# A sparsemax threshold's correction: one sum over the full row first, and the whole Newton loop only behind it

## The chip, the cores and the metric

The kernel runs on one core of a Trainium2 chip. The metric is device microseconds of one execution. Of the kernel before, three runs were timed (the median counts), and one more execution was profiled; every row below is of that one.

## What is computed

One transformer block on x of (8, 512, 128) float32: attention with 16 heads of width 8, layer norm, a mixture of eight experts with two chosen and one shared, layer norm. The attention's weights are no softmax but a sparsemax of each causal row of scores:

```python
def sparsemax_lastdim(z):
    z_sorted = jnp.flip(jnp.sort(z, axis=-1), axis=-1)
    cs = jnp.cumsum(z_sorted, axis=-1)
    rho = jnp.arange(1, d + 1, dtype=z.dtype)
    support = 1.0 + rho * z_sorted > cs
    k = jnp.maximum(jnp.sum(support, axis=-1, keepdims=True), 1)
    tau = (take_along_axis(cs, k - 1) - 1.0) / k
    return jnp.maximum(z - tau, 0.0)
...
att = jnp.einsum('bhqd,bhkd->bhqk', q, k) * (1.0 / math.sqrt(hd))
att = jnp.where(causal[None, None], att, -jnp.inf)
att = sparsemax_lastdim(att)
```

Each row so has a threshold tau for which the values above it, less tau, sum to one. The inputs are drawn from a fixed seed.

## The kernel before

Eight batches of 512 positions are worked one behind the other. A batch has 64 tiles of scores: 16 heads by four blocks of 128 queries, each against the 128, 256, 384 or 512 keys that causality leaves. A list of items, made once by a planner (`Order`, `schedule`, with a cost in microseconds for each kind of item), sets the order on every engine; an engine takes from that list the kinds it has a part in and works them strictly in turn. So PE goes through `count_short`, `fix`, `turn_tau`, the experts of an earlier batch with the next batch's scores between them, and then the attention (`transposed`, `times_v`), and DVE through `flags`, `fix`, and the next batch's `scores`. SP issues all DMAs.

**Thresholds.** PE makes a tile of scores in PSUM (L727, L729). DVE takes the eight largest of each of four interleaved chunks of the keys (three for the first 128; L994). When all 64 tiles are through, `thresholds` merges the chunks to the 16 largest of a row, takes their prefix sums (L1032), and from them tau for all rows at once (L1036). That is right unless a row has more values above tau than were kept. `short` (L1042) marks a row where the eighth of some chunk, or the sixteenth of all, is above tau. PE sums the marks of a tile (`count_short`, L736), and `flags` (L1048 to L1057) writes a list of the tiles in which any row is marked.

**Correction.** `fix` on PE and on DVE run the same loop over that list (`flagged_tiles`); where nothing is listed a branch jumps over it. Code for the loop stands twice in each batch: for up to eight listed tiles, and for the case of more. For one tile, PE makes its scores again, now for all 512 keys, in the bank `misc` (L747, L749). DVE then takes Newton steps on the 128 thresholds: the sum over the row of what lies above tau (L1063, with an accumulator), the count of it (L1065, the same), and tau plus (sum - 1) / count (L1068 to L1071). `FEW` = 3 steps are written out. Then `fix_open` (L1082) marks the rows whose sum in the third step was over 1 + `CLOSE` (3e-6), PE counts them (L753), DVE reads the count into a register (L1085, L1087), and if it isn't zero 21 more steps run in a loop. The copy at L1091 puts tau back. PE waits for the tried steps, and for the last tile's end before it makes the next one's scores.

Behind the last tile DVE negates all thresholds (L1097); PE turns them (L760), ACT and POOL split them in three bfloat16 parts (L894 to L898, L606, L608), and a DMA puts these as three more rows under the queries, so that the attention's products come out with tau taken off. PE's first `transposed` of the batch waits for them.

Of the kernel before, what the change touches and what calls it, by code (L numbers as in the profile page):

```python
# [7 lines left out]
ALU = mybir.AluOpType  # L8
# [30 lines left out]
EPS = 1e-5  # L39
SBANKS = 3  # L40
NEWTON = 24
FEW = 3
CLOSE = 3e-6
JOBS = 40
SCALE = 1.0 / float(HD) ** 0.5
# [222 lines left out]
def program(nc, x, w_attn, b_attn, w_proj, b_proj, router_w, expert_bias, w1, w2, w3, sw1, sw2, sw3, out):  # L268
# [13 lines left out]
    with ctx:  # L282
        def sb(name, shape, dt=F32):
            return ctx.enter_context(nc.sbuf_tensor(name, shape, dt))

        def ps(name):
            return ctx.enter_context(nc.psum_tensor(name, [P, T], F32))
# [9 lines left out]
        zeros = sb("zeros", [P, T], BF16)  # L297
# [41 lines left out]
        fix_tau = sb("fix_tau", [P, 1])  # L339
        fix_sum = sb("fix_sum", [P, 2])  # L340
        fix_over = sb("fix_over", [P, T], BF16)
        fix_over2 = sb("fix_over2", [P, T], BF16)
        fix_open = sb("fix_open", [P, 1], BF16)
# [38 lines left out]
        misc = ps("misc")  # L382
# [100 lines left out]
        def take_turn(eng, sem):  # L483


            eng.wait_ge(sem, 1)
            eng.sem_clear(sem)
# [481 lines left out]
        def _(dve):  # L969
# [91 lines left out]
            def newton_step():  # L1061

                nc.vector.scalar_tensor_tensor(out=fix_over[:], in0=misc[:], scalar=fix_tau[:, 0:1], in1=zeros[:],  # L1063
                                               op0=ALU.subtract, op1=ALU.max, accum_out=fix_sum[:, 0:1])
                nc.vector.tensor_scalar(fix_over2[:], misc[:], fix_tau[:, 0:1], 0.0,  # L1065
                                        ALU.is_gt, ALU.add, accum_out=fix_sum[:, 1:2])
                dve.drain()
                nc.vector.reciprocal(fix_sum[:, 1:2], fix_sum[:, 1:2])  # L1068
                nc.vector.tensor_scalar(fix_sum[:, 0:1], fix_sum[:, 0:1], 1.0, None, ALU.subtract)
                dve.drain()  # L1070
                nc.vector.scalar_tensor_tensor(out=fix_tau[:], in0=fix_sum[:, 0:1], scalar=fix_sum[:, 1:2],  # L1071
                                               in1=fix_tau[:], op0=ALU.mult, op1=ALU.add)
                dve.drain()

            def fix(r):
                nc.vector.tensor_copy(fix_tau[:], tau[:, bass.ds(r, 1)])
                take_turn(dve, fix_scores)
                dve.drain()
                for _ in range(FEW):
                    newton_step()  # L1080

                nc.vector.tensor_scalar(fix_open[:], fix_sum[:, 0:1], CLOSE, None, ALU.is_gt  # L1082
                                        ).then_inc(fix_tried, 1)
                take_turn(dve, fix_counted)
                nc.vector.tensor_copy(open_i[:], y_ps[0:1, 0:1])  # L1085
                dve.drain()
                still = dve.value_load(open_i[0:1, 0:1], min_val=0, max_val=P)  # L1087
                with dve.If(still):
                    with dve.Fori(0, NEWTON - FEW):
                        newton_step()  # L1090
                nc.vector.tensor_copy(tau[:, bass.ds(r, 1)], fix_tau[:]).then_inc(fix_done, 1)  # L1091
                dve.drain()

            def fix_thresholds(b):

                flagged_tiles(dve, fix)
                nc.vector.tensor_scalar(neg_tau[:], tau[:], -1.0, None, ALU.mult).then_inc(tau_final, 1)  # L1097
# [109 lines left out]
```

## Time and profile before

| | us |
|---|---|
| median of three runs | 868.15 |
| lowest, highest | 867.82, 869.67 |
| the profiled execution, its own time | 866.58 |
| its span, first to last instruction | 864.6 |

| engine | busy us | share of the span | instructions |
|---|---|---|---|
| PE (matmul) | 619.3 | 72% | 3780 |
| PE's weight loads | 357.1 | 41% | 3781 |
| DVE | 641.6 | 74% | 2613 |
| ACT | 374.0 | 43% | 817 |
| POOL | 404.0 | 47% | 555 |

The mean granted clock of PE was 0.863 of full speed; it has two levels, 0.50 (1.2 GHz) and 1.00 (2.4 GHz). A grouped line gives the line in the kernel, engine, operation, output and inputs, shapes and the count, then busy time and the mean of one, then the idle time of the engine just before these instructions and what ended it. "issue" there is idle time in which the engine waited for nothing that the profile shows. A line of the timeline gives start and duration in us, and in brackets the idle time before. An operation with an accumulator shows as two instructions, itself and `DVE_READ_ACCUMULATOR`.

### The profile page before, as it was taken

How to read it: one execution, taken by the hardware profiler on the slowest of the kernel's cores; microseconds unless marked ns; L12 is line 12 of the kernel's file. 1: busy time of each engine (PE TensorE's matmuls, PEld its weight loads, DVE VectorE, ACT ScalarE, POOL GpSimd, SP SyncE). 2: the span in 40 equal slices, each digit the busy share in tenths (PEclk: the TensorE clock that was granted, in tenths of full speed). 3: DMA queues.
4: the chain of work that ended last, by engine and by line, in shares of the span. 5: the costliest groups of instructions: out<-in, count | busy, mean ns of one | idle time of the engine just before them, and what ended most of it. 6: DMA issues, size and time to landing. Idle time of an engine off the chain costs nothing. (4 is left out here: it accounts for less than half of the span.)

```text
span 864.6 us, 12890 instructions
## 1 busy us (share of the span) xinstructions
PE 619.3 (72%) x3780; PEld 357.1 (41%) x3781; DVE 641.6 (74%) x2613; ACT 374.0 (43%) x817; POOL 404.0 (47%) x555
## 2 busy tenths in 40 slices
PE   3572089259774997779778977897727986799575
PEld 1330044125343643554356435643415444456264
DVE  7499778986895789868987889689966989332132
ACT  2200037115631575347534753475303742476543
POOL 4200024222464535964488448844835329844233
PEclk9855559757988899999899989999967989989878
DMA  6320000210230003200230023002300020020020
GB/s 177 103 77 0 0 18 12 93 34 13 99 109 1 16 26 127 81 16 26 105 103 16 26 99 109 16 14 100 109 0 16 14 99 1 16 111 0 1 111 12
DMA packets 41629, 45.53 MB, mean 53 GB/s; under 512 B 4560, under 2 KB 39504, under 8 KB 39504
## 3 DMA queue, kind: packets, MB, share of 16 engines
q1 hardware_dynamic: 41552, 44.65, 15.4%
q8 instruction: 31, 0.51, 0.2%
q14 instruction: 46, 0.38, 0.1%
HBM read 23.14 MB, written 2.23 MB: 29 GB/s over the span
## 5 line engine op out<-in xcount | busy, mean ns | idle before, releaser
L994 DVE MAX8 top<-s_ps 128x8 f32<-128x64 f32 (+4 forms) x1920 | 312.3, 235 | 79.1 <-PE s_ps L729 77.6
L910 ACT ACTIVATE p_t<-t_ps 128x512 f32<-128x512 f32 x320 | 181.0, 596 | 84.6 <-PE t_ps L775 80.1
L727 PE MATMUL s_ps<-k_st,q_st 72*128 72x128 bf16 (+3 forms) x512 | 154.3, 343 | 29.5 <-DVE top L994 14.9
L638 POOL TENSOR_SCALAR_AFFINE_SELECT p_t<-p_t 128x512 f32<-128x512 f32 x128 | 98.0, 780 | 146.8 <-ACT p_t L910 141.6
L775 PE MATMUL t_ps<-q_st,k_st 75*128 75x384 bf16 (+3 forms) x512 | 122.6, 315 | 13.1 <-ACT p_t L910 10.2
L681 POOL TENSOR_TENSOR hid<-hid,gate 128x256 f32<-128x256 f32 x128 | 108.1, 845 | 43.5 <-DVE hid L1175 23.6
L667 POOL TENSOR_TENSOR hid<-silu,lin 128x256 f32<-128x256 f32 x108 | 102.8, 953 | 47.3 <-ACT lin L938 46.8
L729 PE MATMUL s_ps<-mask_q,ident 128*128 128x128 bf16 x512 | 115.7, 243 | 0.0
L788 PE MATMUL y_ps<-p_t,v_pad 128*32 128x512 f32 (+3 forms) x1024 | 97.4, 483 | 17.9 <-POOL p_t L638 17.9
L727 PEld LDWEIGHTS s_ps<-k_st,q_st 72*128 72x128 bf16 x512 | 53.3, 105 | 120.2 <-DVE top L994 82.1
L845 PE MATMUL t_ps<-hid,wd 128*128 128x256 f32 x216 | 72.3, 417 | 41.6 <-POOL hid L681 39.7
L775 PEld LDWEIGHTS t_ps<-q_st,k_st 75*128 75x128 bf16 x512 | 44.0, 102 | 55.0 <-ACT p_t L910 35.0
L845 PEld LDWEIGHTS t_ps<-hid,wd 128*128 128x128 f32 x216 | 36.5, 193 | 66.9 <-POOL hid L681 60.8
L894 ACT COPY tau_t<-misc 64x128 f32<-64x128 f32 x8 | 2.1, 258 | 136.7 <-PE misc L760 136.7
L729 PEld LDWEIGHTS s_ps<-mask_q,ident 128*128 128x128 bf16 x512 | 55.5, 108 | 10.4 <-issue 3.5
L937 ACT ACTIVATE silu<-work 128x256 f32<-128x256 f32 x54 | 20.7, 383 | 72.1 <-PE work L837 42.4
L788 PEld LDWEIGHTS y_ps<-p_t,v_pad 128*32 128x32 f32 x1024 | 25.5, 115 | 61.9 <-issue 39.7
L606 POOL TENSOR_TENSOR tau_rest<-tau_t,tau_parts 64x128 f32<-64x128 f32 x8 | 3.4, 421 | 101.1 <-ACT tau_parts L896 101.1
L1175 DVE TENSOR_TENSOR hid<-silu,lin 128x256 f32<-128x256 f32 x36 | 16.0, 444 | 46.3 <-ACT lin L938 44.9
L937 ACT ACTIVATE silu<-t_ps 128x256 f32<-128x256 f32 x54 | 20.7, 383 | 63.1 <-POOL hid L681 36.5
L595 POOL TENSOR_TENSOR rest<-rest,parts 128x512 f32<-128x512 f32 x16 | 18.5, 1155 | 50.2 <-ACT parts L876 50.2
L1012 DVE TENSOR_TENSOR m_b<-m_a 128x1024 f32<-128x1024 f32 (+1 forms) x32 | 39.3, 1229 | 0.0
(149 smaller groups left out, 1022.1 us busy)
## 6 DMA issues: line engine op xcount, KB each, us to landing
gate<-gates_t SPq DMA_DIRECT2D x16, 1024.0 KB, 5.6
q_st<-parts SPq DMA_DIRECT2D x72, 128.0 KB
k_st<-parts SPq DMA_DIRECT2D x72, 128.0 KB
x_in<-in_L_attn_x SPq DMA_DIRECT2D x8, 256.0 KB, 2.6
x_res<-in_L_attn_x SPq DMA_DIRECT2D x8, 256.0 KB, 2.8
out<-f_summed SPq DMA_DIRECT2D x8, 256.0 KB, 2.2
wu<-in_L_ffn_w SPq DMA_DIRECT2D x1, 512.0 KB, 5.4
wv<-in_L_ffn_w SPq DMA_DIRECT2D x1, 512.0 KB, 6.3
```

The costliest lines, as they stand in the source:

```text
L638: last = nc.gpsimd.affine_select(out=on_diagonal, in_=on_diagonal, compare_op=ALU.is_ge, fill=0.0, base=0, pattern=[[0, 4], [1, P]], chann ...
L667: product = nc.gpsimd.tensor_tensor(h[:], silu[j % 2][:], lin[j % 2][:], ALU.mult)
L681: nc.gpsimd.tensor_tensor(h3, h3, gate[half][:, :, k - 1, :], ALU.mult).then_inc(hid_ready, 1)
L727: nc.tensor.matmul(bank[:, 0:w], q_st[p][0:KROWS, h * T + qt * P:h * T + qt * P + P], k_st[p][0:KROWS, h * T:h * T + w], start=True, stop= ...
L729: nc.tensor.matmul(bank[:, w - P:w], ident16[:], mask_q[:, T - P:T], start=False, stop=True).then_inc(s_ready, 1)
L775: last = nc.tensor.matmul(bank[:, col:col + w], k_st[p][0:KTAU, h * T + kt * P:h * T + kt * P + P], q_st[p][0:KTAU, h * T + kt * P:h * T + ...
L788: last = nc.tensor.matmul(y_ps[32 * j:32 * j + 32, kt * P:T], v_pad[:, kt, 4 * j + g, :], p_t[blk][:, j, at:at + w], start=(g == 0 and blk ...
L845: nc.tensor.matmul(o_ps[:, half * HALF:(half + 1) * HALF], wd[:, k, :], hid[j % (LAG + 1)][:], start=k == 0, stop=k == NJ - 1).then_inc(do ...
L910: nc.scalar.activation(dst, src, ACT.Relu).then_inc(p_ready, 1)
L937: nc.scalar.activation(silu[j % 2][:], bank[:, 0:HALF], ACT.Silu).then_inc(up_act, 1)
L994: last = nc.vector.max(top[:, r, k, :], s_ps[(b.n * ROWSETS + r) % SBANKS][:, k:w:count])
L1012: link(nc.vector.tensor_tensor(d[:, :, 1, :], s[:, :, 0, :], s[:, :, 1, :], ALU.min))
```

## The change

`FEW` goes. `fix` on DVE takes one sum over the full row at the threshold as it was found, and tests it against 1 + `CLOSE`; all 24 steps run in the loop if a row is over it, and none otherwise. `newton_step` is as it was, and so are PE's part and the planner's cost of an item.

```diff
-FEW = 3
...
                 nc.vector.tensor_copy(fix_tau[:], tau[:, bass.ds(r, 1)])
                 take_turn(dve, fix_scores)
                 dve.drain()
-                for _ in range(FEW):
-                    newton_step()
-
-                nc.vector.tensor_scalar(fix_open[:], fix_sum[:, 0:1], CLOSE, None, ALU.is_gt
+
+                nc.vector.scalar_tensor_tensor(out=fix_over[:], in0=misc[:], scalar=fix_tau[:, 0:1], in1=zeros[:],
+                                               op0=ALU.subtract, op1=ALU.max, accum_out=fix_sum[:, 0:1])
+                dve.drain()
+                nc.vector.tensor_scalar(fix_open[:], fix_sum[:, 0:1], 1.0 + CLOSE, None, ALU.is_gt
                                         ).then_inc(fix_tried, 1)
                 take_turn(dve, fix_counted)
                 nc.vector.tensor_copy(open_i[:], y_ps[0:1, 0:1])
                 dve.drain()
                 still = dve.value_load(open_i[0:1, 0:1], min_val=0, max_val=P)
                 with dve.If(still):
-                    with dve.Fori(0, NEWTON - FEW):
+                    with dve.Fori(0, NEWTON):
                         newton_step()
```

## Rows read from the trace of the kernel before

**Rows 1.** Grouped lines of DVE: line, operation, shapes, count, busy, mean ns, idle.

```profile
L1063 DVE SCALAR_TENSOR_TENSOR fix_over<-misc,fix_tau,zeros 128x512 bf16<-128x512 f32 x12 | 9.0, 750 | 4.6 <-PE misc L749 4.0
L1065 DVE TENSOR_SCALAR_CACHE_REDUCE fix_over<-misc,fix_tau 128x512 bf16<-128x512 f32 x12 | 8.9, 746 | 0.0
...
L1097 DVE TENSOR_SCALAR neg_tau<-tau 128x64 f32<-128x64 f32 x8 | 2.1, 258 | 8.5 <-issue 8.5
...
L1091 DVE COPY tau<-fix_tau 128x1 f32 x4 | 0.6, 154 | 4.0 <-issue 4.0
```

**Rows 2.** Timeline of DVE, third batch's tile: start, duration, instruction, idle before.

```profile
270.77 0.75 DVE L1063 SCALAR_TENSOR_TENSOR fix_over<-misc,fix_tau,zeros 128x512 bf16<-128x512 f32 x1 [1.27 <-PE misc L749]
271.45 0.08 DVE L1063 DVE_READ_ACCUMULATOR fix_over<-misc,fix_tau,zeros 128x1 f32 x1
...
272.12 0.08 DVE L1065 DVE_READ_ACCUMULATOR fix_over<-misc,fix_tau 128x1 f32 x1
272.28 0.16 DVE L1068 RECIPROCAL fix_sum<-fix_sum 128x1 f32<-128x1 f32 x1
...
272.87 0.75 DVE L1063 SCALAR_TENSOR_TENSOR fix_over<-misc,fix_tau,zeros 128x512 bf16<-128x512 f32 x1
...
277.04 0.16 DVE L1082 TENSOR_SCALAR fix_open<-fix_sum 128x1 bf16<-128x1 f32 x1
277.65 0.15 DVE L1085 CAST open_i<-y_ps 1x1 int32<-1x1 f32 x1 [0.46 <-PE y_ps L753]
279.05 0.15 DVE L1091 COPY tau<-fix_tau 128x1 f32 x1 [1.25 <-issue]
280.31 0.20 DVE L1097 TENSOR_SCALAR neg_tau<-tau 128x64 f32<-128x64 f32 x1 [1.10 <-issue]
```

**Rows 3.** Timeline of DVE: first sum and open test, first and seventh batch.

```profile
98.91 0.75 DVE L1063 SCALAR_TENSOR_TENSOR fix_over<-misc,fix_tau,zeros 128x512 bf16<-128x512 f32 x1 [1.43 <-PE misc L749]
...
105.55 0.16 DVE L1082 TENSOR_SCALAR fix_open<-fix_sum 128x1 bf16<-128x1 f32 x1
...
633.80 0.75 DVE L1063 SCALAR_TENSOR_TENSOR fix_over<-misc,fix_tau,zeros 128x512 bf16<-128x512 f32 x1 [1.11 <-PE misc L749]
...
640.07 0.16 DVE L1082 TENSOR_SCALAR fix_open<-fix_sum 128x1 bf16<-128x1 f32 x1
...
643.52 0.75 DVE L1063 SCALAR_TENSOR_TENSOR fix_over<-misc,fix_tau,zeros 128x512 bf16<-128x512 f32 x1 [0.16 <-PE misc L749]
...
649.78 0.16 DVE L1082 TENSOR_SCALAR fix_open<-fix_sum 128x1 bf16<-128x1 f32 x1
```

**Rows 4.** Stretches: length, busy of PE, PEld, DVE, ACT, POOL, clock, DMA, GB/s.

```profile
98.00:109.00 11.00, 1.12 (x5) 0.38 (x5) 6.24 (x25) 0.00 (x0) 0.00 (x0) 0.50 0.00 1
268.00:280.00 12.00, 0.90 (x3) 0.27 (x3) 6.80 (x30) 0.00 (x0) 2.84 (x5) 0.69 0.01 2
632.00:653.00 21.00, 2.13 (x7) 0.61 (x8) 12.59 (x51) 0.00 (x0) 2.10 (x4) 0.56 0.00 1
280.56:286.00 5.44, 5.44 (x17) 4.00 (x18) 1.88 (x11) 1.36 (x5) 2.29 (x4) 0.50 0.05 13
652.95:658.00 5.05, 5.05 (x16) 3.70 (x17) 1.61 (x10) 1.36 (x5) 2.29 (x4) 0.50 0.04 10
```

**Rows 5.** Timeline of POOL and ACT beside the third batch's tile.

```profile
270.36 0.72 POOL L681 TENSOR_TENSOR hid<-hid,gate 128x256 f32<-128x256 f32 x1
...
281.02 0.26 ACT L894 COPY tau_t<-misc 64x128 f32<-64x128 f32 x1 [13.45 <-PE misc L760]
```

**Rows 6.** Timeline of DVE, the negation in four batches without a flagged tile.

```profile
182.45 0.20 DVE L1097 TENSOR_SCALAR neg_tau<-tau 128x64 f32<-128x64 f32 x1 [1.66 <-issue]
...
370.30 0.70 DVE L1097 TENSOR_SCALAR neg_tau<-tau 128x64 f32<-128x64 f32 x1 [1.70 <-issue]
...
458.78 0.20 DVE L1097 TENSOR_SCALAR neg_tau<-tau 128x64 f32<-128x64 f32 x1 [0.28 <-issue]
...
743.45 0.19 DVE L1097 TENSOR_SCALAR neg_tau<-tau 128x64 f32<-128x64 f32 x1 [1.22 <-issue]
```

## Prediction, made before the changed kernel ran

> **What bounds the kernel now.** The page's shares come first: no engine is busy for more than three quarters of the span, so a few microseconds on one engine count only where nothing else runs. Next the grouped lines of DVE [rows 1]. The full-row sum of the Newton step (L1063) and its count (L1065) ran 12 times each, the copy that ends a flagged tile's correction (L1091) 4 times. 12 / 4 = 3: four tiles were flagged in the whole run, each ran exactly the three written-out steps, and the loop of 21 more ran for none. So the change has four places to act in.
>
> The timeline shows where they lie: one tile in the first batch, one in the third, two in the seventh [rows 2, 3]. In the third batch the first sum starts at 270.77, the second step at 272.87, the test that asks whether a row is open (L1082) at 277.04, the tile ends at 279.05, and the negated thresholds (L1097) leave at 280.31. Who works beside it? By the stretches around the tiles [rows 4], PE is busy for 1.12 of 11, 0.90 of 12 and 2.13 of 21 us, ACT for 0.00 in all three, and the DMA engines show a share of 0.00, 0.01 and 0.00. POOL has 2.84 and 2.10 us of work in the last two. In the third batch that ends with the row at 270.36 plus 0.72, thus at 271.08, and ACT sits idle for 13.45 us until the thresholds come [rows 5]. The reader is to see one engine in a chain and four that stand behind it: what DVE saves here is not covered by anything.
>
> **The change, part by part.** Removed per flagged tile: all from the first sum to the open test. The stretches are read off as start minus start [rows 2, 3]: 105.55 - 98.91 = 6.64 us in the first batch; 277.04 - 270.77 = 6.27 in the third; 640.07 - 633.80 = 6.27 and 649.78 - 643.52 = 6.26 in the seventh. Together 25.44.
>
> Added per tile: one sum of the same form on the same tiles, its accumulator read, a drain, the same test with another constant. No row has to be borrowed: in the third batch the accumulator read starts 271.45 - 270.77 = 0.68 after the sum, and behind the last accumulator read of a step the next small instruction starts, drain included, 272.28 - 272.12 = 0.16 later [rows 2]. 0.84 us a tile, 3.36 for four.
>
> Net: 25.44 - 3.36 = **22.1 us** off DVE, 5.80 in the first batch and 5.43 in each of the other tiles. The scores that PE makes for a tile, PE's count of open rows, DVE's read of it (277.65), the jump past the loop and the copy at 279.05 stay as they are. The order in which the planner issues the work stays too, as its cost for a correction is untouched.
>
> Does the chain behind keep the 22.1? In the third batch the thresholds would leave at 280.31 - 5.43 = 274.88, and POOL, the last to finish, has been done since 271.08: 3.8 us in hand, so the shift is whole. In the seventh they move by twice as much, but the stretch is longer too. From there the trip of the thresholds (PE, ACT, POOL, one DMA) and everything queued on PE behind it start earlier by the same amount, and no transfer is in flight that could come late. What is late next is the same trip as before.
>
> **Whether a row is open** is a question of data; the trace does not show it. Before, the test looks at the sum that the third step measured, after two corrections. Now it looks at the sum for the uncorrected threshold. A flag says only that the last of the eight kept values of some chunk lies above the threshold, so that a ninth may be missing. I worked the scores, the kept values, the thresholds and the flags out from the reference's own inputs in float32: the flagged tiles are one each in the first and third batch and two in the seventh, which is what the trace has. In all four the flagged row has lost nothing; the largest excess of any of their 512 rows over a sum of one is 1.2e-6, and 1.7e-6 with the last place of queries and keys varied. The limit is 3e-6. So I take it that the loop runs for none.
>
> **Costs that the trace bounds but does not fix.** PE's clock: after the wait PE works for 5.44 and 5.05 us at a granted 0.50, the lower of its two levels, having stood nearly idle during the correction [rows 4]. If it came back at once, half of 10.5 us would be saved, 5.2; if it took twice as long, 5.2 would be lost. I take 0, as the rise follows the work that resumes, and keep the ends.
>
> The jump past the correction in batches without a flag: DVE stands before the negation for 0.28 us in one batch, and for 1.66, 1.70 and 1.22 in three others, with nothing to wait for [rows 6]; all eight batches together have 8.5 us of it, 1.06 each in the mean [rows 1]. The change takes two of the three written-out steps, and most of the third, out of both copies of the correction in every batch, so every later instruction of DVE lies elsewhere. Eight jumps at 0.28 would save 8.5 - 2.2 = 6.3; eight at 1.70 would cost 13.6 - 8.5 = 5.1. I take 0: rows of both kinds stand beside each other, and nothing in them says which a batch will get.
>
> The Trainium skill's Runtime: NRT & Kernel Launch, Instruction fetch mechanics, says that a taken branch whose target lies outside the two blocks of instructions held by the engine must wait for a fetch. By that rule a shorter jump leaves the blocks less often and the rows near 1.7 would turn into rows near 0.28. No run here shows yet which it is; the rows of both sizes for one jump agree with it.
>
> **Sum.** The profiled execution took 866.58 us, a span of 864.6 and 2.0 around it. 866.58 - 22.1 = 844.5. The median of the three runs shown, 868.15, is 1.6 above that execution; 868.15 - 22.1 = **846.0**, which I give, as a median of runs is what will be compared.
>
> **The rivals.**
> *A row is open.* One mechanism on the other side: rounding on the chip, unlike float32 as I worked it, puts one row's first sum over 1 + 3e-6, and the tile then runs all 24 steps. A step costs 272.87 - 270.77 = 2.10 us [rows 2], so 24 cost 50.4, plus a branch a pass, between nothing and the 1.25 us that DVE idles past the loop (279.05 back to 277.80): up to 30. A tile gains 5.5 closed and loses some 45 open; with four tiles the first open one decides. One open: 846.0 + 50.4 = 896, up to 926; all four: 1048 or more. For it: three steps would hide a rough first sum, as each step corrects towards what it measures. Against it: the third step's sums were within 3e-6 for all rows of four tiles, which a coarse accumulation would hardly give, and the worked excess leaves almost a factor of two.
>
> *The jumps get cheap.* The three dear jumps of rows 6 fall to 0.28: 1.66 + 1.70 + 1.22 - 0.84 = 3.7 more, 842.3. For it: the stretch to jump over shrinks in every batch. Against it: it also moves by a different amount in each batch, so a cheap one may turn dear.
>
> *The clock gives part back.* PE resumes earlier in the same spell of idleness, and its return to the upper level comes no earlier than before: in each of the two later places PE then works up to 5.4 (third batch) and 10.9 us (seventh) longer at half speed. For this to hold in full the rise would have to be tied to the time and not to the work; half of the third batch's 5.4 and as much in the seventh give 5.4 back: 851.4. For it: in both stretches PE is busy for all of the time at 0.50, so it is the bound there. Against it: the two stretches are nearly equal (5.44 and 5.05) behind idle spells of different length.
>
> **How the numbers follow.** Chances: 0.75 for 846.0, 0.10 for the cheap jumps, 0.10 for the clock, 0.05 for an open row. Without the last, the bounds of clock and jumps, which will not all fall on one side, and the 1.5 us by which runs differ give 840.5 to 851.5. The open row is left out, with the far ends of both bounds. About 0.2% (1.7 us) is what a measurement of this kernel can tell from no change. Every case but the open row is faster by far more than that: 0.94 faster, 0.05 slower, and 0.01 for losses that add up to the whole gain.
>
> **What the profile after would show.** Right: four full-row sums, no count of L1065's kind at all, and a stretch from sum to test of 0.84 in each tile; thresholds that leave 5.4 us sooner after PE's scores; the same idle time in PE's wait for them, less 22. Wrong: counts in multiples of 24 (an open row); four sums and a total gain under 15 (then look at PE's clock behind each tile first, and at the idle time before the negation in the five batches without a flag).

## The result

The changed kernel took 841.3 us (median of 4 runs, 839.22 to 845.32), the kernel before 867.99 (4 runs, 865.44 to 869.67). The ratio is 0.9701 with a 95% interval of 0.9656 to 0.9745: 26.7 us faster by the medians, between 22 and 30 by the interval. The forecast was 846.0 in 840.5 to 851.5, so the result lies 0.8 us inside the lower end of the range. The profiled execution took 839.22 us, its span is 837.2, and the mean granted clock is 0.876 against 0.863.

The grouped lines of DVE in the changed kernel; line numbers are one lower up to the edit, and the same from the test (L1082) on:

```profile
L1097 DVE TENSOR_SCALAR neg_tau<-tau 128x64 f32<-128x64 f32 x8 | 1.6, 196 | 5.7 <-issue 4.8 <-DVE list_i L1056 0.9
...
L1079 DVE SCALAR_TENSOR_TENSOR fix_over<-misc,fix_tau,zeros 128x512 bf16<-128x512 f32 x4 | 3.0, 751 | 4.1 <-remote 4.1
...
L1091 DVE COPY tau<-fix_tau 128x1 f32 x4 | 0.6, 154 | 4.0 <-issue 4.0
```

Against [rows 1]: the sum now runs 4 times in place of 12, the count of L1065's kind is gone, and the loop ran for no tile. Two things stand beside that. The idle time behind the loop (L1091) is unchanged at 4.0 us, but the idle time before the negation (L1097, where `neg_tau` is made) has fallen from 8.5 to 5.7, though the change touches no instruction there.

The timeline of DVE for the third batch's tile, answering to [rows 2]:

```profile
266.81 0.75 DVE L1079 SCALAR_TENSOR_TENSOR fix_over<-misc,fix_tau,zeros 128x512 bf16<-128x512 f32 x1 [1.24 <-remote]
267.48 0.08 DVE L1079 DVE_READ_ACCUMULATOR fix_over<-misc,fix_tau,zeros 128x1 f32 x1
267.64 0.16 DVE L1082 TENSOR_SCALAR fix_open<-fix_sum 128x1 bf16<-128x1 f32 x1
268.26 0.15 DVE L1085 CAST open_i<-y_ps 1x1 int32<-1x1 f32 x1 [0.46 <-PE y_ps L752]
269.31 0.15 DVE L1091 COPY tau<-fix_tau 128x1 f32 x1 [0.90 <-issue]
270.94 0.20 DVE L1097 TENSOR_SCALAR neg_tau<-tau 128x64 f32<-128x64 f32 x1 [1.48 <-issue]
```

From sum to test it is 267.64 - 266.81 = 0.83 us, where the forecast had 0.84.

The negation in the five batches without a flagged tile, of which those of the second, fourth, fifth and eighth answer to [rows 6]:

```profile
176.65 0.20 DVE L1097 TENSOR_SCALAR neg_tau<-tau 128x64 f32<-128x64 f32 x1 [0.30 <-issue]
...
358.22 0.20 DVE L1097 TENSOR_SCALAR neg_tau<-tau 128x64 f32<-128x64 f32 x1 [0.29 <-issue]
...
444.88 0.20 DVE L1097 TENSOR_SCALAR neg_tau<-tau 128x64 f32<-128x64 f32 x1 [0.26 <-issue]
...
531.29 0.20 DVE L1097 TENSOR_SCALAR neg_tau<-tau 128x64 f32<-128x64 f32 x1 [0.32 <-issue]
...
714.94 0.20 DVE L1097 TENSOR_SCALAR neg_tau<-tau 128x64 f32<-128x64 f32 x1 [0.88 <-DVE list_i L1056]
```

Below, "jump" is short for this branch past a correction that has nothing to do; it is called dear where DVE idles for 0.88 us or more and cheap where it idles for 0.43 or less. Two of the three dear jumps of before have become cheap and the third shorter: 1.66, 1.70 and 1.22 in the second, fourth and eighth batch became 0.30, 0.29 and 0.88. In the third batch, which has a flagged tile, the idle time rose from 1.10 to 1.48.

PE's clock behind the tiles, by stretches of 2 us (length, PE busy, granted clock, DMA share, GB/s):

```profile
272.00:274.00 2.00, 2.00 (x7) 0.50 0.00 0
274.00:276.00 2.00, 2.00 (x12) 0.76 0.10 24
276.00:278.00 2.00, 2.00 (x13) 1.00 0.47 132
...
626.00:628.00 2.00, 0.74 (x3) 0.50 0.03 8
628.00:630.00 2.00, 2.00 (x7) 0.51 0.00 0
630.00:632.00 2.00, 2.00 (x14) 1.00 0.09 20
```

PE's work resumes behind the negations at 270.94 and 627.01. It then stays at the lower level for some 4 us in the third batch and 3 in the seventh, where [rows 4] had over 5 in both.

To see where the time went, each batch is measured from one start of the reduction that makes tau (L1036 before, L1035 now) to the next one's. Three such starts before, for the third, fourth and fifth batch:

```profile
257.83 1.22 DVE L1036 TENSOR_REDUCE tau<-m_b 128x64 f32<-128x1024 f32 x1
...
358.49 1.22 DVE L1036 TENSOR_REDUCE tau<-m_b 128x64 f32<-128x1024 f32 x1
...
447.01 1.22 DVE L1036 TENSOR_REDUCE tau<-m_b 128x64 f32<-128x1024 f32 x1
```

and the same three in the changed kernel:

```profile
253.91 1.22 DVE L1035 TENSOR_REDUCE tau<-m_b 128x64 f32<-128x1024 f32 x1
...
348.63 1.22 DVE L1035 TENSOR_REDUCE tau<-m_b 128x64 f32<-128x1024 f32 x1
...
433.11 1.22 DVE L1035 TENSOR_REDUCE tau<-m_b 128x64 f32<-128x1024 f32 x1
```

The third batch's stretch goes from 358.49 - 257.83 = 100.66 to 94.72 us, the fourth's from 88.52 to 84.48. The fourth has no flagged tile. All seven stretches, for the kernels of the experiments too, each from its one profiled execution (f marks a batch with flagged tiles):

| us | 1 f | 2 | 3 f | 4 | 5 | 6 | 7 ff | 1 + 3 + 7 |
|---|---|---|---|---|---|---|---|---|
| before | 82.7 | 83.7 | 100.7 | 88.5 | 88.8 | 85.9 | 110.7 | 294.0 |
| changed | 79.6 | 84.0 | 94.7 | 84.5 | 87.1 | 86.8 | 97.4 | 271.7 |
| after_again | 79.8 | 84.1 | 93.4 | 87.2 | 86.8 | 86.0 | 100.3 | 273.4 |
| long_jump | 78.0 | 85.8 | 93.9 | 91.4 | 85.1 | 92.2 | 97.9 | 269.8 |
| long_exact | 79.8 | 83.7 | 93.7 | 92.2 | 86.0 | 85.6 | 99.5 | 273.0 |
| short_jump | 83.0 | 84.3 | 100.4 | 85.1 | 86.7 | 87.7 | 110.6 | 294.0 |
| three_in_loop | 83.3 | 84.1 | 100.6 | 85.7 | 86.3 | 86.8 | 110.5 | 294.4 |
| few6 | 89.6 | 84.3 | 107.1 | 85.1 | 86.7 | 91.5 | 123.9 | 320.6 |
| stall_4th | 79.7 | 84.1 | 94.8 | 88.2 | 86.4 | 86.7 | 97.7 | 272.2 |
| stall_2nd | 79.8 | 85.3 | 93.2 | 86.4 | 86.7 | 85.1 | 101.3 | 274.3 |
| after_short | 79.9 | 84.2 | 93.5 | 87.1 | 86.8 | 86.0 | 100.4 | 273.7 |
| limit_2e6 | 77.1 | 84.0 | 94.7 | 84.4 | 87.1 | 86.7 | 97.4 | 269.2 |
| no_correction | 73.1 | 83.9 | 86.8 | 86.0 | 85.8 | 86.3 | 88.6 | 248.5 |

The last column adds the unrounded stretches. The flagged batches together gave 294.04 - 271.68 = 22.4 us, the fourth 4.0 (1.4 in the second profile of the same kernel, after_again), and the rest of the 27.4 us of span is small and of both signs.

### The profile page after: what moved, and what is told of

It is laid out like the page before. It is cut to its first block and busy times, and to the rows that moved or that the text cites. A ratio compares the mean times of both kernels' runs of the same rounds, so it can differ in the third digit from the quotient of the medians.

```text
span 837.2 us, 12778 instructions
## 1 busy us (share of the span) xinstructions
PE 613.8 (73%) x3776; PEld 354.9 (42%) x3781; DVE 622.1 (74%) x2537; ACT 374.3 (45%) x817; POOL 403.5 (48%) x555
## 5 line engine op out<-in xcount | busy, mean ns | idle before, releaser
L909 ACT ACTIVATE p_t<-t_ps 128x512 f32<-128x512 f32 x320 | 181.1, 596 | 85.8 <-PE t_ps L774 81.2
L726 PE MATMUL s_ps<-k_st,q_st 72*128 72x128 bf16 (+3 forms) x512 | 152.5, 339 | 31.2 <-DVE top L993 15.7
L774 PE MATMUL t_ps<-q_st,k_st 75*128 75x384 bf16 (+3 forms) x512 | 123.5, 316 | 13.3 <-ACT p_t L909 10.5
L680 POOL TENSOR_TENSOR hid<-hid,gate 128x256 f32<-128x256 f32 x128 | 109.9, 859 | 44.0 <-DVE hid L1175 23.7
L666 POOL TENSOR_TENSOR hid<-silu,lin 128x256 f32<-128x256 f32 x108 | 100.5, 931 | 43.5 <-ACT lin L937 42.8
L787 PE MATMUL y_ps<-p_t,v_pad 128*32 128x512 f32 (+3 forms) x1024 | 95.4, 471 | 18.5 <-POOL p_t L637 18.4
L1175 DVE TENSOR_TENSOR hid<-silu,lin 128x256 f32<-128x256 f32 x36 | 15.8, 440 | 46.8 <-ACT lin L937 44.0
```

Of the source, the lines that this page charges most:

```text
L666: product = nc.gpsimd.tensor_tensor(h[:], silu[j % 2][:], lin[j % 2][:], ALU.mult)
L680: nc.gpsimd.tensor_tensor(h3, h3, gate[half][:, :, k - 1, :], ALU.mult).then_inc(hid_ready, 1)
L726: nc.tensor.matmul(bank[:, 0:w], q_st[p][0:KROWS, h * T + qt * P:h * T + qt * P + P], k_st[p][0:KROWS, h * T:h * T + w], start=True, stop= ...
L774: last = nc.tensor.matmul(bank[:, col:col + w], k_st[p][0:KTAU, h * T + kt * P:h * T + kt * P + P], q_st[p][0:KTAU, h * T + kt * P:h * T + ...
L787: last = nc.tensor.matmul(y_ps[32 * j:32 * j + 32, kt * P:T], v_pad[:, kt, 4 * j + g, :], p_t[blk][:, j, at:at + w], start=(g == 0 and blk ...
L909: nc.scalar.activation(dst, src, ACT.Relu).then_inc(p_ready, 1)
```

## The experiments

The theory on trial (A) was that the gain is 22 us of Newton steps, about 3 us of jumps that became cheap because DVE's later instructions lie elsewhere, and a little of PE's clock. The rival (B) was that only the steps count and the rest of the 26.7 is chance.

**The changed kernel again** (after_again), with no edit.

> The changed kernel once more, timed against the one before in five rounds. Theory A (the gain is 22.1 us of Newton steps plus about 3 us of jumps that became cheap plus 1 to 2 us of PE's lower clock that came back sooner): 26 to 28 us faster, ratio near 0.969; the five negations without a flagged tile stand idle for about 0.3 us in four and 0.9 in one, as in the first profile. Rival B (the first comparison was lucky by 4 us, the gain is the 22.1 of the steps): 22 us faster, ratio near 0.9745.

842.45 us (6 runs) against 867.42, ratio 0.9707 (0.9657 to 0.9757): 25.4 us. The idle times before the negation came out again as 0.29, 0.29, 0.26, 0.32 and 0.88. They belong to the program and not to the run. The times favour A, but the interval reaches down to 21 us, so times alone don't exclude B.

**The code put back without the work** (long_jump and long_exact). In the changed kernel, inside the branch that is not taken:

```diff
                 with dve.If(still):
-                    with dve.Fori(0, NEWTON):
+                    for _ in range(2):
+                        newton_step()
+                    for _ in range(6):
+                        dve.drain()
+                    with dve.Fori(0, NEWTON - 2):
                         newton_step()
```

> The changed kernel with 22 instructions of DVE put back in each copy of the correction, in the branch that is not taken (two steps and six drains ahead of the loop), so that every later instruction of DVE lies where it lay before the change; the output is not touched. Theory A: the dear jumps come back, 1.66, 1.70 and 1.22 us before the negation in the second, fourth and eighth batch, and the time is 3 us above the changed kernel's, near 844. Rival B (where the code lies does not matter): the idle times stay near 0.3 and the time is that of the changed kernel within 1 us.

850.45 us, ratio 0.9788 (0.9747 to 0.9828), 8 us above the 842.45 of the changed kernel timed beside it. The idle time before the negations rose to 11.5 us: 2.05, 2.27, 0.28, 2.01 and 1.22 in the five batches. The sixth batch's:

```profile
539.58 0.43 DVE L1101 TENSOR_SCALAR neg_tau<-tau 128x64 f32<-128x64 f32 x1 [2.01 <-issue]
```

Rival B, by which the idle times would have stayed, is out, but the sizes were not those of before. The expectation was wrong in one point: an accumulator's read is an instruction too, so each copy was one short, two a batch, and the later code did not lie where it had. With a seventh drain it does:

> As the run before with the instructions put back, but with one more drain in each copy, since an accumulator's read is an instruction of its own and the earlier edit came out one short per copy: 30 of DVE's instructions went from a copy, 30 stand there now in the branch that is not taken. Every later instruction now lies exactly where it lay in the kernel before. If the place alone decides a jump's cost: idle times before the negation as in the kernel before, 1.66, 1.70, 0.28, 0.29 and 1.22 us in the five batches without a flagged tile, sum 8.5, time near 846 (22.1 us below the kernel before plus what PE's clock gives). If what was executed just ahead of the jump counts too: dear jumps in other batches, as in the earlier run (2.05, 2.27, 0.28, 2.01), and 848 to 851.

848.35 us, ratio 0.9779 (0.9740 to 0.9818). The timeline of DVE, the five negations:

```profile
181.35 0.20 DVE L1101 TENSOR_SCALAR neg_tau<-tau 128x64 f32<-128x64 f32 x1 [1.62 <-issue]
...
363.85 0.65 DVE L1101 TENSOR_SCALAR neg_tau<-tau 128x64 f32<-128x64 f32 x1 [1.76 <-issue]
...
452.96 0.20 DVE L1101 TENSOR_SCALAR neg_tau<-tau 128x64 f32<-128x64 f32 x1 [0.27 <-issue]
...
539.08 0.20 DVE L1101 TENSOR_SCALAR neg_tau<-tau 128x64 f32<-128x64 f32 x1 [0.43 <-issue]
...
724.72 0.20 DVE L1101 TENSOR_SCALAR neg_tau<-tau 128x64 f32<-128x64 f32 x1 [1.22 <-issue]
```

The reader is to lay this beside [rows 6]: 1.66, 1.70, 0.28 and 1.22 stand again at 1.62, 1.76, 0.27 and 1.22, each in its own batch, in a kernel that does the work of the changed one. So the place of the code decides a jump's cost, and two instructions a batch, added up over the batches, are enough to turn the sixth batch's jump from 0.43 to 2.01. What is left of the gain at the old places is 868.11 - 848.35 = 19.8 us (15.8 to 22.6 by the interval), and that holds the 22.1 of the steps. By the medians the moved code is worth 848.35 - 842.45 = 5.9 us; the two intervals of the gain, 15.8 to 22.6 and 21.1 to 29.8, overlap by little, so its sign is fairly sure and its size is not. Not all that the profile shows is the jumps' either: of the 6.2 us by which its span is longer than after_again's, 2.6 lie ahead of the first threshold (93.26 against 90.64), and that start differs as much between limit_low and limit_2e6 (93.23 and 90.81), whose edit changes one constant.

What a dear jump waits for stands in the traces, though the profile calls it "issue". The DMA queues of the 2 us up to the fourth batch's negation hold in the kernel before (368.30 to 370.30; packets, MB, share)

```profile
q8 instruction: 1, 0.02, 3.0%
q14 instruction: 1, 0.01, 1.1%
```

and no such line in the changed kernel (356.22 to 358.22). Both queues carry blocks of instructions; q14 moved 46 packets, 0.38 MB in all, in the kernel before. Of the 40 jumps in batches without a flagged tile of eight kernels (before, changed, long_jump, long_exact, few6, short_jump, after_short, three_in_loop), 17 were dear, and ahead of each a packet of q14 started, 0.9 to 2.0 us before the negation. Of the 23 cheap ones, 21 have none in the 3.6 us before. The other two are the sixth batch's in the kernel before and in long_exact (0.29 and 0.43), where it started 1.5 us or so before DVE fell idle, while DVE still worked. So a dear jump is one at which instructions are being fetched. That DVE waits for that packet is inferred from this agreement, as no view names it as the releaser; q8 is out as the cause, since the dear jumps of the second and eighth batch have no packet of it.

**A shorter jump without the gain** (short_jump). In the kernel before, the second copy of the correction, which never ran, loses its written-out steps and the branch on the open rows, and has one loop of 24 steps in their place:

```diff
+            def fix_all(r):
+                nc.vector.tensor_copy(fix_tau[:], tau[:, bass.ds(r, 1)])
...
+                with dve.Fori(0, NEWTON):
+                    newton_step()
...
             def fix(r):
+                copies[0] += 1
+                if copies[0] % 2 == 0:
+                    return fix_all(r)
```

> The kernel before with its three steps per flagged tile as they were, but with the second copy of the correction, which never runs with these inputs, cut from 36 instructions and a test to a bare loop of 24 steps: the jump past the correction is 31 instructions shorter, the change's is 44 shorter. Theory A: most dear jumps fall to 0.3 us, 2 to 4 us faster than before. Rival B: no difference, within 1 us. A third way (it is not the length but where the target happens to lie): some of the five idle times rise and some fall, and the sum changes either way by up to 4 us.

866.65 us (12 runs), ratio 0.9979 (0.9946 to 1.0012). Before the negations DVE idles 5.0 us in place of 8.5, and the fourth batch falls from 88.5 to 85.1, as in the changed kernel. The median moved by 0.8 us only, with an interval of 4.7 faster to 1.0 slower: it can't be told from the 3.5 us of idle time saved nor from nothing. On the time itself, then, the worth of the cheap jumps is shown only by the two kernels above.

**Three passes of a loop** (three_in_loop). In the kernel before:

```diff
-                for _ in range(FEW):
+                with dve.Fori(0, FEW):
                     newton_step()
```

> The kernel before with its three written-out steps run by a loop of three passes, the same work for a flagged tile and a jump that is 24 instructions shorter in each batch. It prices a pass of the loop. Forecast: a pass costs 2.10 us and a branch of 0.1 to 1.25 us, so the four tiles take 1 to 15 us more, less what cheaper jumps give (0 to 4 us).

866.43 us, ratio 0.9971 (0.9944 to 0.9999). In its third batch one pass starts at 274.32 and the next at 276.70, 2.38 us where a written-out step took 2.10; 0.36 of a pass is idle time at the loop's branch. From first sum to open test the four tiles take 27.93 us in place of 25.44, thus 2.5 more, and the idle time before the negations is 2.8 us less than before. The two nearly cancel, at the gain's end of what was expected.

**Twice the steps** (few6), in the kernel before: `FEW = 6`.

> The kernel before with six written-out steps for a flagged tile in place of three: 12 steps more, 2.10 us each, 25.2 us. If every microsecond of a tile's steps is on the path, near 892 to 893. Both copies grow by 30 instructions, so jumps get dearer if length decides: up to 4 us more. If the clock absorbs part of it (PE comes back at the lower level either way), 20 to 25.

895.20 us, ratio 1.0323 (1.0275 to 1.037): 27.1 us more, of which the three flagged stretches hold 320.64 - 294.04 = 26.6, for 12 steps forecast at 25.2 (from first sum to open test the four tiles took 25.9 more). Within what the stretches show, all of a tile's steps are on the path, when they are added as when they are taken away. The longer copies did not make all jumps dearer: the fourth batch's fell to 0.31 (its stretch to 85.1), the second's and sixth's rose to 2.56 and 2.76 (the sixth's stretch to 91.5). Length alone is not the rule.

**A wait put into one batch** (stall_4th and stall_2nd). In the changed kernel, behind the correction of one batch:

```diff
                 flagged_tiles(dve, fix)
+                if b.n == 3:
+                    for part in range(2):
+                        nc.vector.tensor_tensor(m_b[:, part * T:part * T + T], m_a[:, 0:T], m_a[:, T:2 * T], ALU.max)
+                    dve.drain()
```

> The changed kernel with two 0.69 us operations and a drain on DVE ahead of the negation in the fourth batch alone, where no tile is flagged: about as long as a dear jump lasts beyond a cheap one (1.4 us). If a dear jump costs more than its own length because PE's clock falls behind it: the fourth batch gets 4 to 6 us longer (tau to tau from 84.5 or 87 to 91), the clock of the 25 us behind the negation falls from 1.00 to about 0.9, and the time is 3 to 6 us above the changed kernel's. If a wait costs its own length: 1.4 us, clock 1.00.

843.22 us, ratio 0.9712 (0.9673 to 0.9750): no change that can be measured against the changed kernel's 0.9701 and 0.9707. The expected 3 to 6 us did not show in the time; an interval of 3.3 us to either side doesn't exclude 3. The fourth batch's stretch is 88.2, against 84.5 and 87.2 in the two profiles of the changed kernel. What did come as expected is the clock. The 25 us behind the fourth batch's negation, by stretches (length, PE, PEld, DVE, ACT, POOL, clock, DMA, GB/s), first in the kernel before:

```profile
370.30:395.30 25.00, 22.79 (x143) 15.13 (x147) 19.84 (x119) 13.41 (x31) 15.76 (x26) 0.93 0.05 14
```

in the changed kernel:

```profile
358.22:383.22 25.00, 23.29 (x163) 14.89 (x163) 20.46 (x125) 15.06 (x35) 17.05 (x29) 1.00 0.09 25
```

in long_exact:

```profile
363.85:388.85 25.00, 22.85 (x132) 15.30 (x133) 18.61 (x110) 12.21 (x30) 15.13 (x26) 0.87 0.05 14
```

and in stall_4th:

```profile
360.40:385.40 25.00, 22.95 (x144) 15.12 (x147) 19.85 (x120) 13.54 (x32) 16.34 (x27) 0.93 0.05 14
```

PE is as busy in all four, but gets through 163 products where it waited 0.29 us for the negation, and 132 to 144 where it waited longer. The same holds in all the runs: behind the fourth batch's negation the clock is 1.00 in every kernel with a cheap jump there or none (ten profiles) and 0.87 to 0.93 in every one with a dear jump or the wait (four); behind the sixth's it is 0.87 in long_jump and 0.93 in few6, the two with a dear jump there, and 1.00 elsewhere. The stretches of the fourth batch go from 84.4 to 87.2 us with a cheap jump, and from 88.2 to 92.2 with a dear one or the wait. The means are 85.7 and 90.1, 4.4 us apart for a wait some 1.4 to 2 us longer, and in the sixth batch the two dear jumps stand at 92.2 and 91.5, against 85.1 to 87.7 in the other twelve profiles. That a wait costs more than its own length, by what PE then does at the lower level, is thus borne out by the clock and by the stretches of single profiles. It is not shown by the time: the one kernel that adds a wait and nothing else, stall_4th, was no slower that could be measured.

> The same two operations in the second batch, where a dear jump (1.66 before, 0.30 after) left the time from tau to tau at 83.7 and 84.0 us. If something else ends the second batch's stretch: no change within 1 us. If the wait is on the path there too: 1.4 us more, or more than that with the clock.

The edit is the same with `b.n == 1`. 845.29 us, ratio 0.973 (0.9693 to 0.9768), 3 us above the changed kernel and inside both intervals. The second batch's stretch is 85.3 in place of 84.0 and 84.1: 1.2 of the 1.4 us are on the path. A dear jump there had cost nothing in the kernel before and in long_exact (83.7 both) and little in few6 (84.3 with 2.56 us of idle time), but 1.7 us in long_jump (85.8). The clock of the 25 us behind the negation is 0.56, 0.56 and 0.57 in the first three and 0.50 in long_jump, stall_2nd and the changed kernel, so in the first three PE's clock may have given back what the jump took. Why it rose earlier there is not settled.

**Still shorter code** (after_short), the changed kernel with the second copy as in short_jump.

> The changed kernel with the second copy of the correction, which never runs here, as a bare loop of 24 steps without a test: 11 instructions fewer in each batch than the change has. If a shorter jump is a cheaper one: at most 1 us faster, since four of the five jumps are at 0.3 already. If only the place counts: idle times before the negation anywhere between 0.3 and 1.7, the time up to 6 us above the changed kernel's, or the same.

844.37 us, ratio 0.9719 (0.9687 to 0.9751), the same as the changed kernel. Four jumps are at 0.27 to 0.30, the eighth batch's went from 0.88 to 1.25. No version tried that keeps the correction is measurably faster than the changed kernel.

**The limit of the test** (limit_low and limit_2e6), in the changed kernel: `CLOSE = 6e-7` and `CLOSE = 2e-6`.

> The changed kernel with the limit on the excess of the first sum lowered from 3e-6 to 6e-7. The excesses worked out in float32 for the four tiles are 0.95e-6, 0.72e-6, 1.19e-6 and 0.83e-6, so all four are open and each runs 24 steps in the loop. A pass of the loop took 2.38 us in the run with three passes; 4 x 24 x 2.38 = 228 us more than the changed kernel, near 1070. If the chip's sums are nearer to one than the worked ones, fewer tiles open, each 57 us less; if they were rougher, nothing would show here, but the limit of 3e-6 leaves them closed.

1072.91 us, ratio 1.2349. The grouped lines of DVE:

```profile
L1062 DVE SCALAR_TENSOR_TENSOR fix_over<-misc,fix_tau,zeros 128x512 bf16<-128x512 f32 x96 | 72.1, 751 | 37.5 <-issue 37.5
L1064 DVE TENSOR_SCALAR_CACHE_REDUCE fix_over<-misc,fix_tau 128x512 bf16<-128x512 f32 x96 | 71.7, 747 | 0.0
```

96 = 4 x 24: all four tiles were open, and 37.5 / 96 = 0.39 us of a pass is idle time at the branch. Against the two medians of the changed kernel a tile costs (1072.9 - 842) / 4 = 58 us.

> The changed kernel with the limit at 2e-6. Worked in float32 the four excesses lie between 0.7e-6 and 1.7e-6: no tile open, four full-row sums and none of the loop's, time as the changed kernel's. A tile that opens adds 57 us and would say that the limit of 3e-6 had been a near thing.

One run of 837.06 us, with 4 sums and none of the loop's. So in every tile the largest excess on the chip lies between 6e-7 and 2e-6, where the float32 working had put it; the limit of 3e-6 leaves a factor of 1.5 at the least.

**Without the correction** (no_correction). PE's and DVE's `flagged_tiles` calls are deleted.

> The changed kernel without any correction: neither PE nor DVE looks at the list of flagged tiles, so the scores of the four tiles, their sums, their counts and all jumps are left out (the flags are still made). It bounds what is left to gain. From the changed kernel's profile a tile takes 7 us from its first copy to its last, and the eight negations idle 5.7 us in all; so 4 x 7 + 5 = 33 us below the changed kernel at the most if all of it is on the path, near 809. A rival, that part of it is hidden behind POOL's backlog: in the third and seventh batch POOL works until about 4 us behind PE's scores for the tile, which would cut the gain by up to 8 us, near 817.

815.49 us, ratio 0.9405 (0.9366 to 0.9444), 27 us below the changed kernel and not 33. The bound had been put too high: in the third batch of the changed kernel, from the last score of the two tiles ahead (264.70) to the negation (270.94) it is 6.2 us. The first, third and seventh stretch gave 271.7 - 248.5 = 23.2, so nearly all of the path counts, and POOL's backlog hid none that could be seen: the third fell by 7.9, more than its 6.2. The clock of the 25 us behind that negation was 1.00 there and 0.92 in the changed kernel, which may be the rest.

## Why the prediction was right, and where it was not

*Four tiles, three steps each, none open.* Right by the counts: 4 sums, no count, no pass of the loop. limit_2e6 and limit_low bracket the excess that had been worked out.

*25.44 us removed, 3.36 added, all of it on the path.* Right in size: 0.83 us a tile from sum to test, 22.4 us from the three flagged stretches (20.6 in the second profile, 21.1 in long_exact), and 26.6 where few6 adds 25.2. By batch it looks less right: in the first profile the first batch gave 3.1 us where 5.8 were forecast, and the seventh 13.3 for 10.9. There the kernels that do the work of the changed one differ from one another, though DVE takes the same time. The 25 us behind the seventh batch's negation, in the kernel before, the changed kernel and after_again:

```profile
652.69:677.69 25.00, 23.25 (x139) 15.43 (x143) 18.93 (x116) 13.11 (x30) 15.11 (x25) 0.89 0.05 14
...
627.01:652.01 25.00, 23.25 (x156) 15.28 (x157) 19.84 (x122) 14.37 (x33) 15.15 (x25) 0.94 0.06 14
...
627.95:652.95 25.00, 23.24 (x135) 15.46 (x135) 18.69 (x114) 12.84 (x30) 15.08 (x25) 0.88 0.05 14
```

With the clock about as it was, 0.88 or 0.89 in after_again, after_short and stall_2nd, the stretch is 100.3 to 101.3, thus 9.4 to 10.5 us below the kernel before; with 0.94, in the first profile, limit_2e6 and long_jump, it is 97.4 to 97.9. In the first batch the products that PE gets through in the 25 us tell the same: limit_2e6 with 136 has 77.1, 5.6 us below the kernel before with 134, and the first profile with 119 has 79.6. So where PE is as fast behind the negation, the steps gave about what was forecast, and PE's speed moved each of these two batches by some 3 us.

*The jumps, taken as 0.* This is the step that failed. The rival that had a chance of 0.10 came true in the main: 8.5 us of idle time became 5.7, and its figure, 842.3, is nearer to the 841.3 measured than the forecast. That the range still held the result is owed to the bounds kept for this term and the clock, and in part to luck, as nothing said which way they would fall. long_exact shows the cause. The term may also have been priced too low, since it counted a jump's length alone, and in the fourth batch PE's clock falls behind a dear one. The Trainium skill's Runtime: NRT & Kernel Launch, Instruction fetch mechanics, says that a taken branch out of the two held blocks of instructions waits for a fetch. The traces agree: one jump costs 0.4 us or less, or 0.9 to 2.8 us, by where the code lies and not by what it does, and all 17 dear ones have a packet of q14 ahead of them. The reading of it that shorter means cheaper does not hold by itself, as few6's longer code made the fourth batch's jump cheap and after_short's shorter one the eighth's dearer, 1.25 for 0.88.

*PE's clock, taken as 0.* The rival that time is given back did not come in the third and seventh batch: in the first profile the work at the lower level got shorter by 1 to 2 us in each, not longer. In the third this held in every profile that does the changed kernel's work (a clock of 0.91 to 0.93 over the 25 us behind the negation, for 0.88 in the kernel before). In the seventh it did not hold in after_again (0.88 for 0.89), so there it belongs to the execution and not to the change.

*The open row.* It did not come; its price, 58 us a tile by limit_low, lies in the 50 to 80 forecast.

*Sum.* 22.1 of steps and 2.8 of idle time at jumps leave 1.8 of the 26.7 measured. That may be PE's clock, but it is less than the interval leaves open to either side, and the clock's part in the time was not measured by itself. The interval of 22 to 30 would just hold the steps alone. The prediction put what a measurement can tell at 1.7 us; the intervals here are 5 to 9 us wide.

## What to carry to other kernels

A loop that is there for rare cases should be paid for only when one is found, and whether a case is found is a question to the data: work it out on the real inputs with its margin, and set the limit one way and the other to see that the chip agrees. When an edit adds or removes instructions on an engine that branches, the branches behind it may change their price; put the same number of instructions back where they never run, to tell the moved code from the removed work, and look whether a packet of the instruction queue starts ahead of a branch that idles. And beside the length of a wait ahead of PE, look at what its clock does behind it, by the granted clock and by how many products it gets through.

## What was not expected of the hardware

Two instructions a batch moved one jump from 0.43 to 2.01 us (sixth batch, long_exact and long_jump), two by 0.4 to 0.5, and the fifth and eighth batch's not at all.

In short_jump the granted clock is recorded as 1.00 through the first batch and most of the second. The stretch from 40 to 120 us (length, PE busy, clock, DMA, GB/s) in that kernel, then in the one before:

```profile
40.00:120.00 80.00, 36.22 (x156) 1.00 0.11 34
```

```profile
40.00:120.00 80.00, 36.66 (x157) 0.50 0.10 32
```

The products were no faster for it. The largest products of the scores (L727), from 50 to 70 us in short_jump, in the same stretch of the kernel before, and from 132 to 146 us of the kernel before, where its clock is recorded as 1.00:

```profile
L727 PE MATMUL s_ps<-k_st,q_st 72*128 72x512 bf16 x9 | 5.7, 634 | 0.0
```

```profile
L727 PE MATMUL s_ps<-k_st,q_st 72*128 72x512 bf16 x9 | 5.7, 634 | 0.0
```

```profile
L727 PE MATMUL s_ps<-k_st,q_st 72*128 72x512 bf16 x5 | 1.9, 386 | 0.0
```

A product took 634 ns under the recorded 1.00 of short_jump as under the 0.50 of the kernel before, and 386 at the upper level. So the record of the clock and the products do not agree in that stretch; why is not known. The mean clock over the span was 0.901 against 0.863 and the span 865.8 against 864.6. after_short did the same (0.914, and 634 ns), and of the 45 executions of the kernel before that were timed with the experiments, 9 have a mean clock of 0.901 to 0.916, at 865.7 to 875.3 us; so this does not come from the edit. A mean granted clock says little of a kernel's time; the time of one product, or the count of products in a stretch, says whether the clock was there.
